# A transformer kernel on one core: two table entries move the next quad's transposition, queries' and keys' products one place earlier

## The chip, the core and the metric

The kernel runs on one core of a Trainium2 chip. A core has five engines with a queue each: TensorE (PE, matrix products and transpositions, weights loaded by PEld), VectorE (DVE), ScalarE (ACT), GpSimd (POOL) and SyncE (SP, which starts transfers). Each queue runs in order; semaphores tie them together. The metric is the device time of one launch in microseconds, the median of several runs. Before the change it is 1951.7 us (three runs, 1947.8 to 1954.19).

## The reference

Four layers follow each other on `x` of shape 32 x 128 x 128 (32 sequences of 128 tokens with 128 channels), each a cross attention on `ctx` (77 keys) and a feed-forward part. Three of the cross attentions have 16 heads of width 8 and project their input, and so does the self attention in the first layer's feed-forward part. All four have this form, with their own weights:

```python
q = split_heads(layernorm(x) @ Wq + bq)
k = split_heads(ctx @ Wk + bk)          # self attention: of the normed x, 128 keys, causal
v = split_heads(ctx @ Wv + bv)
attn = softmax(einsum('bhqd,bhkd->bhqk', q, k) / sqrt(8))
x = x + (merge_heads(attn @ v) @ Wo + bo)
```

The rest (a dense mixture of eight experts, a routed mixture of sixteen, an int8 linear layer, a masked attention with a linear layer) is not touched by the change.

## The kernel before

The work runs in eight phases one after the other: L0x, L0s, L0m, L1x, L1a, L1b, L2x, L3. The change concerns the four **projecting attention stages**: L0x, L1x and L2x (77 keys) and L0s (128 keys, the self attention). L2x also gathers, while it runs, the outputs of the routed experts on POOL and adds them on DVE; L0s also selects largest scores for a later mask on DVE.

A stage goes through eight **quads** g = 0 to 7, of four sequences each; a sequence in a quad is an **element** u = 0 to 3. For each element PE computes the scores twice: once with queries in rows (`scores`, L1889, in two halves, from which DVE takes maxima, L1196), and once with keys in rows (`scores_t`, L1908 and L1911), with the maxima taken off. In between the maxima are transposed (`maxima_t`, L1897, PE) and copied to `mT` (L795, ACT). ACT then takes the exponential (L882), PE multiplies with the values (`values`, L1925), one element behind, and DVE divides (L1212, L1216).

Each quad g also prepares quad g+1, in five **front steps** that all use one PSUM bank, `bankA`, one after the other:

- `t`: four transpositions of the normed input `xn` (L1689, PE), then ACT copies them to `nT` (L766, in L0s L768). They wait for `normed` (POOL wrote `xn`, L588 and L590) and `vtmp_done` (DVE has emptied bankA).
- `q`: the queries' product (L1860, PE, 512 columns), evacuated by ACT (L780). It waits for `nT`.
- `k`: the keys' product (L1865, PE, 308 columns, 512 in L0s), evacuated by ACT in four instructions, one for each place of a head in its group (L788). It waits for the queries' evacuation.
- `o`: the output product of quad g-1 (L1876, PE). It waits until the keys are evacuated (`kx_done`) and the last quotient of quad g-1 is there.
- `v`: the values' product of quad g+1 (L1870, PE), then DVE takes it (L1188, L1190), and POOL spreads it (L622, L624).

The table `slots` says where they stand: (u, 1) is right behind `maxima_t` of element u, ahead of its `scores_t`; on ACT, behind the copy of `mT` and ahead of the exponential. (u, 2) is at the end of element u, behind `values`; on ACT, behind the exponential. PE's loop is written out; ACT, DVE and POOL run quads 1 to 6 in loops. In quad 0 there is no `o`, in quad 7 no `t`, `q`, `k`, `v`. DVE and POOL do not read the places of `t`, `q` and `k`.

Of the kernel before, what the change touches and what calls it, by code (L numbers as in the profile page):

```python
# [59 lines left out]


def slots(p):
    return dict(t=(0, 2), q=(1, 1), k=(1, 2), o=(2, 1), v=(3, 1))


class Signal:
# [24 lines left out]
def program(nc, a, out):  # L91
    ctx = ExitStack()
    with ctx:
# [668 lines left out]
        def _(act):  # L762
# [105 lines left out]
            def tiled_body(p):  # L868
                keys, at = ATT[p]["keys"], slots(p)

                def body(g, par, more, behind):
                    for u in range(U):
                        tiled_maxima(p, g, u)
                        if more:
                            for what in "tq":
                                if at[what] == (u, 1):
                                    tiled_evac(p, g + 1, 1 - par, what)
                            if at["k"] == (u, 1):
                                tiled_evac(p, g + 1, 1 - par, "k", range(PER))
                        act.wait_ge(*st_ps.at(p, g, u + 1))  # L880
                        act.wait_ge(*pv_ps.at(p, g, u - 1) if behind or u else pv_ps.at(p, 0, 0))
                        act.activation(pt2[0:keys, u % 2, :], ps[0:keys, 0:GROUPS, :].rearrange("k b n -> k (b n)"), ACT.Exp,  # L882
                                       scale=8.0 ** -0.5).then_inc(exp_done.sem, 1)
                        if more:
                            for what in "tq":
                                if at[what] == (u, 2):
                                    tiled_evac(p, g + 1, 1 - par, what)
                            if at["k"] == (u, 2):
                                tiled_evac(p, g + 1, 1 - par, "k", range(PER))
                return body  # L890
# [131 lines left out]
        def _(dve):  # L1022
# [150 lines left out]
            def tiled_body(p):  # L1173

                keys, at = ATT[p]["keys"], slots(p)
                bias = bvo[:, int(p[1]) % 2]

# [508 lines left out]
        def _(pe):  # L1686
# [153 lines left out]
            def tiled(p):  # L1840

                keys, layer, own, at = ATT[p]["keys"], int(p[1]), p == "L0s", slots(p)
                vx, qt = tiled_room(p)
                w, ksrc = (wself, nT) if own else (wx[layer], cq)
# [354 lines left out]
```

## Time and profile before

| | us |
|---|---|
| median of three runs | 1951.7 |
| profiled execution | 1957.33 |
| its span, first to last instruction | 1955.5 |
| PE busy in it | 1613.4 (83%) |
| DVE, ACT, POOL busy | 1281.9, 747.3, 536.0 |
| mean granted clock of PE | 0.874 of full speed |

The profile shows one execution. The granted clock has two levels, 1.00 (2.4 GHz) and 0.50 (1.2 GHz); a mean in between means that both occurred. A timeline row gives start, duration, engine, line, operation, what it writes and reads, a count of merged instructions and, in brackets, the idle time ahead of it with the instruction that ended it. A windows row gives a stretch, its length, the busy time of PE, PEld, DVE, ACT and POOL with their instructions, the mean granted clock of PE, the DMA share and GB/s. Start times in the text are microseconds from the span's start.

### The profile page before, as it was taken

What the parts mean: (1) busy time and instruction counts of PE and PEld (TensorE: products, weight loads), DVE (VectorE), ACT (ScalarE), POOL (GpSimd) and SP (SyncE); (2) the same over time, 40 slices, a digit from 0 to 9 for tenths busy, and PEclk for the clock granted to TensorE, in tenths of its full rate; (3) what the DMA queues carried; (4) which work ended last, traced back from release to release, by engine and by line L of the source; (5) the groups of instructions that cost most, each with busy time, mean ns of one, the idle gap of its engine ahead of it and who ended that gap; (6) DMA issues with size and microseconds to landing.
All of it is one profiled execution on the core that took longest, in us unless ns stands there. A gap on an engine that the chain in (4) does not pass through costs nothing. (4 is left out here: it accounts for less than half of the span.)

```text
span 1955.5 us, 59010 instructions
## 1 busy us (share of the span) xinstructions
PE 1613.4 (83%) x22633; PEld 1130.2 (58%) x22633; DVE 1281.9 (66%) x5688; ACT 747.3 (38%) x1177; POOL 536.0 (27%) x704
## 2 busy tenths in 40 slices
PE   4999959998997999878999756579638989589995
PEld 2666624554555667655666544457415666467774
DVE  2556527787877998973565555569825776658863
ACT  2444413332324666553444222224213444244441
POOL 2111022211101333332221144410245451324433
PEclk9899958998998999985999766789857999789997
DMA  7200000000000000010000000035400000000000
GB/s 205 77 3 3 3 1 8 9 9 11 13 8 17 21 21 21 21 38 1 3 3 3 2 26 26 15 102 151 119 22 25 11 14 3 2 2 8 13 13 17
DMA packets 66733, 52.17 MB, mean 27 GB/s; under 512 B 6603, under 2 KB 59243, under 8 KB 66339
## 3 DMA queue, kind: packets, MB, share of 16 engines
q1 hardware_dynamic: 61219, 41.27, 7.5%
q0 software_dynamic: 4096, 6.86, 1.2%
q8 instruction: 180, 2.95, 0.6%
q14 instruction: 86, 0.70, 0.1%
q10 hardware_dynamic: 1152, 0.39, 0.1%
HBM read 33.26 MB, written 16.78 MB: 26 GB/s over the span
## 5 line engine op out<-in xcount | busy, mean ns | idle before, releaser
L1196 DVE TENSOR_REDUCE nm<-ps 128x8 f32<-128x616 f32 (+1 forms) x256 | 230.8, 902 | 246.4 <-PE ps L1889 239.8
L882 ACT ACTIVATE pt<-ps 77x2048 f32<-77x2048 f32 (+1 forms) x128 | 239.9, 1874 | 268.4 <-PE ps L1911 268.4
L1889 PE MATMUL ps<-arena 32*128 32x308 f32 (+1 forms) x1024 | 240.2, 548 | 27.5 <-DVE nm L1196 27.3
L1489 DVE MATCH_REPLACE8 arena<-top,arena 128x77 f32<-128x77 f32 x1024 | 214.7, 223 | 0.0
L1908 PE MATMUL ps<-arena 32*77 32x128 f32 (+1 forms) x4096 | 196.0, 309 | 16.2 <-ACT mT L795 16.2
L1908 PEld LDWEIGHTS ps<-arena 32*77 32x77 f32 (+1 forms) x4096 | 141.9, 170 | 62.8 <-ACT mT L795 34.5
L1212 DVE RECIPROCAL rcd<-ps 128x128 f32<-128x128 f32 x128 | 122.2, 955 | 53.0 <-PE ps L1925 50.7
L1491 DVE MAX8 top<-arena 128x8 f32<-128x77 f32 x1024 | 156.6, 223 | 0.1
L1925 PEld LDWEIGHTS ps<-pt,arena 77*32 77x32 f32 (+1 forms) x4096 | 107.9, 113 | 73.2 <-issue 72.3
L1925 PE MATMUL ps<-pt,arena 77*32 77x128 f32 (+1 forms) x4096 | 143.9, 283 | 6.9 <-DVE arena L1216 6.9
L1925 PE MATMUL ps<-pt,onesx 77*32 77x128 f32 (+1 forms) x4096 | 142.9, 282 | 0.0
L1996 PEld LDWEIGHTS ps<-arena 128*128 128x128 f32 x1024 | 126.1, 195 | 28.1 <-issue 28.1
L1889 PEld LDWEIGHTS ps<-arena 32*128 32x128 f32 x1024 | 84.7, 202 | 88.4 <-issue 74.2
L1911 PE MATMUL ps<-mT,rsel 32*77 32x128 bf16 (+1 forms) x2048 | 126.5, 227 | 0.0
L1996 PE MATMUL ps<-arena 128*128 128x128 f32 x1024 | 126.4, 278 | 0.0
L1925 PEld LDWEIGHTS ps<-pt,onesx 77*32 77x32 f32 (+1 forms) x4096 | 120.5, 114 | 0.8
L539 POOL TENSOR_SCALAR veps<-mv 128x4 f32<-128x4 f32 x64 | 12.4, 194 | 392.2 <-DVE mv L1032 390.7
L1689 PE MATMUL ps<-ident,xn 128*128 128x128 f32 x208 | 40.2, 325 | 94.9 <-POOL xn L590 69.3
L795 ACT ACTIVATE mT<-ps 128x128 bf16<-128x128 bf16 x128 | 35.7, 279 | 215.3 <-PE ps L1897 215.3
L624 POOL COPY arena<-arena 77x128 f32<-77x128 f32 (+1 forms) x96 | 23.8, 289 | 301.1 <-PE ps L1925 173.1
L842 ACT ACTIVATE pt<-ps 77x1024 f32<-77x1024 f32 x64 | 65.2, 1018 | 81.5 <-PE ps L1787 81.5
L1689 PEld LDWEIGHTS ps<-ident,xn 128*128 128x128 f32 x208 | 26.4, 162 | 110.9 <-issue 77.2
(268 smaller groups left out, 3164.1 us busy)
## 6 DMA issues: line engine op xcount, KB each, us to landing
arena<-aw_in SPq DMA_DIRECT2D x32, 308.0 KB, 3.0
to_experts<-zrow SPq DMA_DIRECT2D x1, 5120.0 KB, 26.8
arena<-to_experts SPq DMA_DIRECT2D x16, 320.0 KB, 3.2
of_experts<-arena SPq DMA_DIRECT2D x16, 320.0 KB, 2.7
arena<-ctx_in SPq DMA_DIRECT2D x2, 1232.0 KB
x_out<-x SPq DMA_DIRECT2D x8, 256.0 KB, 2.3
arena<-w_gate_in SPq DMA_DIRECT2D x16, 88.0 KB, 2.1
arena<-w_up_in SPq DMA_DIRECT2D x16, 88.0 KB, 2.1
```

What stands on the lines that cost most here:

```text
L842: act.activation(to[:, u % 2, :], ps[0:SC, bank:bank + 2, :].rearrange("k b n -> k (b n)"), ACT.Exp).then_inc(done.sem, 1)
L882: act.activation(pt2[0:keys, u % 2, :], ps[0:keys, 0:GROUPS, :].rearrange("k b n -> k (b n)"), ACT.Exp, scale=8.0 ** -0.5).then_inc(exp_do ...
L1196: dve.tensor_reduce(nm[:, u, half * 2 * PER:(half + 1) * 2 * PER].rearrange("q (b h) -> q b h", b=2), ps[:, GROUPS:GROUPS + 2, 0:PER * key ...
L1212: dve.reciprocal(rcd[:], bankB[:, S:2 * S]).then_inc(rc_done.sem, 1)
L1489: last = dve.match_replace(dst[:, i, :], top8[:, i, :], src[:, i, :], SEEN)
L1491: last = dve.max(top8[:, i, :], src[:, i, :])
L1689: last = pe.transpose(dst[:, u * 128:(u + 1) * 128], src[:, u, :], ident[:])
L1889: last = pe.matmul(ps[:, GROUPS + b, 0:PER * keys], qt[par][rows(j), u * S:(u + 1) * S], of_keys(par)[rows(j), u].rearrange("c i k -> c (i ...
L1908: pe.matmul(ps[0:keys, j, i * S:(i + 1) * S], of_keys(par)[rows(j), u, i, :], qt[par][rows(j), u * S:(u + 1) * S], start=not own, stop=False)
L1911: last = pe.matmul(ps[0:keys, j, i * S:(i + 1) * S], rsel[rows(j), i:i + 1].to_broadcast([ROWS, keys]), mT[rows(j), u % 2, :], start=False ...
L1925: last = pe.matmul(bankB[rows(j), part * S:(part + 1) * S], onesx[0:keys, i, :] if part else vx[par][0:keys, u, h, :], pt2[0:keys, u % 2, ...
L1996: last = pe.matmul(psT[1][:, e % 2, u * D:(u + 1) * D], hT[:, e % 2, k, u * S:(u + 1) * S], w2[:, 2 * e + k, :], start=k == 0, stop=k == 1)
```

## The change

Two entries of the table change, one constant each for `t`, `q` and `k`; no instruction is added or removed.

```diff
 def slots(p):
-    return dict(t=(0, 2), q=(1, 1), k=(1, 2), o=(2, 1), v=(3, 1))
+    return dict(t=(0, 1), q=(0, 2), k=(1, 1), o=(2, 1), v=(3, 1))
```

In PE's queue, in the written-out quad 0 of L0x, elements 0 and 1 read as follows. First what stood between the scores of element 1 and the weighted values that end element 1 before (L1925), with what each row waits for:

```order
L1897 MATMUL ps<-identb,mpad 128x128 [waits exp_done,mpad_done]
L1860 MATMUL ps<-nT,wx 128x512 [waits nT_done]
L1908 MATMUL ps<-arena 77x128 [waits exp_done,mT_done]
...
L1925 MATMUL ps<-pt,arena 32x128 [waits v_done,aT_done,exp_done]
L1925 MATMUL ps<-pt,arena 32x128 x15
L1925 MATMUL ps<-pt,onesx 32x128 x16
L1865 MATMUL ps<-cq,wx 128x308 [waits cq_done,qf_done]
L1889 MATMUL ps<-arena 128x308 [waits max_done,kx_done]
```

The same element after the change:

```order
L1897 MATMUL ps<-identb,mpad 128x128 [waits exp_done,mpad_done]
L1865 MATMUL ps<-cq,wx 128x308 [waits cq_done,qf_done]
L1908 MATMUL ps<-arena 77x128 [waits exp_done,mT_done]
...
L1925 MATMUL ps<-pt,arena 32x128 [waits v_done,aT_done,exp_done]
L1925 MATMUL ps<-pt,arena 32x128 x15
L1925 MATMUL ps<-pt,onesx 32x128 x16
L1889 MATMUL ps<-arena 128x308 [waits max_done,kx_done]
```

The keys' product (L1865) has moved from behind the weighted values to the place of the queries' product (L1860), which has moved to the end of element 0, where the four transpositions (L1689) were; these now stand right behind L1897 of element 0.

In ACT's queue, elements 0 and 1 of the same quad (mT is the copy of the transposed maxima, pt the exponential, nT the transposed input, arena the queries at L780 and the keys at L788):

```order
 L795 ACTIVATE mT<-ps 128x128
-L882 ACTIVATE pt<-ps 77x2048
-L766 ACTIVATE nT<-ps 128x512
-L795 ACTIVATE mT<-ps 128x128
-L780 ACTIVATE arena<-ps,bqk 128x512
-L882 ACTIVATE pt<-ps 77x2048
-L788 ACTIVATE arena<-ps,bkm,gmask 128x4x77 x4
+L766 ACTIVATE nT<-ps 128x512
+L882 ACTIVATE pt<-ps 77x2048
+L780 ACTIVATE arena<-ps,bqk 128x512
+L795 ACTIVATE mT<-ps 128x128
+L788 ACTIVATE arena<-ps,bkm,gmask 128x4x77 x4
+L882 ACTIVATE pt<-ps 77x2048
```

The evacuation of the keys (L788) has moved from behind the exponential of element 1 to ahead of it, and so no longer stands ahead of the next copy of mT.

## Rows read from the trace of the kernel before

**Rows 1.** Windows, quads 1 to 6 of L0x, L0s, L1x and L2x.

```profile
71.99:223.83 151.84, 141.02 (x3051) 103.93 (x3049) 92.09 (x203) 71.27 (x84) 24.68 (x52) 0.98 0.01 3
328.17:560.65 232.48, 218.22 (x3242) 124.00 (x3241) 184.74 (x819) 75.98 (x84) 38.78 (x65) 0.96 0.04 10
927.35:1080.36 153.01, 142.45 (x3050) 105.32 (x3048) 92.36 (x203) 71.28 (x84) 33.55 (x51) 0.97 0.01 3
1498.36:1663.79 165.43, 150.04 (x3050) 110.45 (x3049) 116.04 (x288) 71.25 (x84) 74.63 (x108) 0.93 0.04 11
```

**Rows 2.** Timeline of PE in L0x, quad 2, elements 1 and 2.

```profile
102.44 0.23 PE L1897 MATMUL ps<-identb,mpad 128*128 128x128 bf16 x1
...
103.53 0.46 PE L1908 MATMUL ps<-arena 32*77 32x128 f32 x8
...
107.30 0.79 PE L1865 MATMUL ps<-cq,wx 128*128 128x308 f32 x2
108.01 0.79 PE L1889 MATMUL ps<-arena 32*128 32x308 f32 x4
108.73 0.23 PE L1897 MATMUL ps<-identb,mpad 128*128 128x128 bf16 x1
110.28 1.16 PE L1876 MATMUL ps<-wx,arena 128*128 128x128 f32 x8 [1.31 <-ACT arena L788]
111.37 0.46 PE L1908 MATMUL ps<-arena 32*77 32x128 f32 x8
```

**Rows 3.** Timeline of ACT in the same two elements.

```profile
103.73 0.69 ACT L780 ACTIVATE arena<-ps,bqk 128x512 f32<-128x512 f32 x1 [0.74 <-PE ps L1860]
...
104.95 1.87 ACT L882 ACTIVATE pt<-ps 77x2048 f32<-77x2048 f32 x1 [0.54 <-PE ps L1911]
...
108.12 2.11 ACT L788 ACTIVATE arena<-ps,bkm,gmask 128x308 f32<-128x308 f32 x4 [1.29 <-PE ps L1865]
```

**Rows 4.** Timeline of PE in L0x, quad 3, element 0.

```profile
121.39 0.23 PE L1897 MATMUL ps<-identb,mpad 128*128 128x128 bf16 x1
...
122.06 0.46 PE L1908 MATMUL ps<-arena 32*77 32x128 f32 x8 [0.44 <-ACT mT L795]
...
125.83 0.66 PE L1689 MATMUL ps<-ident,xn 128*128 128x128 f32 x4
126.41 0.79 PE L1889 MATMUL ps<-arena 32*128 32x308 f32 x4
```

**Rows 5.** Timeline of POOL: the input of the next transposition finished, three quads.

```profile
44.18 1.04 POOL L590 TENSOR_TENSOR xn<-xn,rstd 128x512 f32<-128x512 f32 x1 [0.18 <-POOL xn L588]
...
103.39 1.04 POOL L590 TENSOR_TENSOR xn<-xn,rstd 128x512 f32<-128x512 f32 x1 [0.18 <-POOL xn L588]
...
1549.39 1.04 POOL L590 TENSOR_TENSOR xn<-xn,rstd 128x512 f32<-128x512 f32 x1 [0.18 <-POOL xn L588]
```

**Rows 6.** Timeline of PE in L0x, quad 7 (no front steps), element 2.

```profile
233.99 0.23 PE L1897 MATMUL ps<-identb,mpad 128*128 128x128 bf16 x1
...
235.09 0.46 PE L1908 MATMUL ps<-arena 32*77 32x128 f32 x8
```

**Rows 7.** Windows: element 2 of quads 2 and 3 of L0x; quads 1 and 2 of L2x.

```profile
108.73:115.86 7.13, 5.82 (x132) 4.52 (x131) 3.22 (x6) 3.54 (x6) 0.00 (x0) 1.00 0.01 2
133.43:142.16 8.73, 7.41 (x132) 5.72 (x130) 3.13 (x6) 3.53 (x5) 0.00 (x0) 0.80 0.01 2
...
1498.36:1529.25 30.89, 29.13 (x511) 21.56 (x509) 17.84 (x44) 11.88 (x14) 12.93 (x20) 0.78 0.06 16
1529.25:1555.03 25.78, 23.14 (x510) 16.90 (x509) 20.06 (x53) 11.87 (x14) 16.23 (x23) 1.00 0.06 17
```

**Rows 8.** Timeline of PE in L0s, quad 2, element 2.

```profile
384.76 1.71 PE L1876 MATMUL ps<-wself,arena 128*128 128x128 f32 x8 [1.22 <-ACT arena L788]
```

**Rows 9.** Timeline of PE in quad 0 of L0x and of L2x, element 0.

```profile
40.95 0.29 PE L1897 MATMUL ps<-identb,mpad 128*128 128x128 bf16 x1
...
1472.57 1.40 PE L1889 MATMUL ps<-arena 32*128 32x308 f32 x4 [15.05 <-DVE nm L1196]
```

## The prediction

> **What bounds the kernel now.** I read the windows of the four stages first, then PE's and ACT's timelines through one quad, then POOL's. The chain of waits follows only the last stage, L3, which the change does not touch, so it says nothing here. In quads 1 to 6 of each stage, 24 quads in all, PE is busy 90% of the time or more (151.84 us with 141.02 busy in L0x, 232.48 with 218.22 in L0s, 153.01 with 142.45 in L1x, 165.43 with 150.04 in L2x), and DVE, ACT and POOL are far from it, DVE in L0s (184.74) being the nearest [rows 1]. So a quad lasts as long as PE's queue, and the question is where PE stands still.
>
> It does so in one place in every quad. In element 2 the maxima are transposed at 108.73, and then `o` waits 1.31 us for ACT's evacuation of the keys; the first product of `scores_t` starts only at 111.37, 2.64 us after the transposition [rows 2]. The evacuation starts at 108.12, since the keys' product ended element 1 only just before, and takes 2.11 us [rows 3]. In L0s the same wait is 1.22 us [rows 8]. Element 1 pays 1.09 us for `q` in that slot (102.44 to 103.53) and 0.71 us for `k` at its end (107.30 to 108.01) [rows 2]. Element 0 has an idle 0.44 us in the slot, waiting for mT, and pays 0.58 us for `t` at its end (125.83 to 126.41) [rows 4].
>
> There is a second price. In every second quad or so the granted clock is half speed right behind that wait: element 2 then takes 8.73 us at a mean clock of 0.80, against 7.13 us at 1.00 [rows 7], 1.6 us more. I count eleven such quads of the 24, and one worse, quad 1 of L2x (30.89 us at 0.78, against 25.78 for the next) [rows 7].
>
> **The change part by part**, for the 18 quads with 77 keys and the 6 of L0s.
>
> (A) `o` no longer waits. The keys' product now runs a half element earlier, so its evacuation is over before `o`. What the slot of element 2 costs then is seen where nothing stands ahead of `o`: in quad 7 it takes 1.10 us (233.99 to 235.09) [rows 6] against 2.64, so 1.54 us go. In L0s the wait is 0.09 shorter, so 1.45. 18 x 1.54 + 6 x 1.45 = 36.4 us.
>
> (B) `k` leaves the end of element 1: 18 x 0.71, and in L0s, where it has 512 columns as `q` has, about 1.02 (q's slot of 1.09 less 0.07 that the transposition takes in it): 12.8 + 6.1 = 18.9 us.
>
> (C) `k` takes q's slot in element 1. It waits for the queries' evacuation, which ends at 103.73 + 0.69 = 104.42, 1.91 us after `q` began [rows 2, 3]. Between `q` and `k` PE now has q's own 1.02, half a score (0.72, 108.01 to 108.73) and the transposition: 1.80. So `k` waits some 0.15 us, and the slot is about 0.07 + 0.15 + 0.71, say 1.0, against 1.09: 18 x 0.1 = 1.8 us. In L0s both have 512 columns and nothing changes.
>
> All front steps share one PSUM bank, which is why each must wait for the evacuation of the one before. The Trainium skill ("Perfetto Trace Analysis", section Matmuls) asks that independent groups rotate through banks so that an evacuation lies under the next group; by that rule the change puts `k` closer to the evacuation it must wait for and the price is this 0.15 us, 2.7 us in all. The row of the wait before the change, 1.31 us, is the same dependence one step further on, so rule and row differ only in which wait is the longer, and the sum stays.
>
> (D) `q` takes t's place at the end of element 0: 1.02 against 0.58, 24 x 0.44 = 10.6 us lost. The queries' evacuation now stands there ahead of the next copy of mT as nT's copy did (0.69 against about 0.6); half a score covers it.
>
> (E) `t` goes into the slot of element 0. That slot is 0.67 us with nothing in it, because mT's copy must come back (121.39 to 122.06) [rows 4]; `t` at 0.58 fits inside. Cost nothing. The cover is the copy; if it were gone, 24 x 0.58 = 14 us. nT's copy on ACT lies ahead of the exponential, which waits for over 1.2 us of `scores_t` anyway.
>
> (F) On ACT the keys' evacuation now stands ahead of exponential 1, and behind that exponential PE's transposition of maxima 2. From the transposition of maxima 1: `k` starts at 0.2, the evacuation 0.82 later (107.30 to 108.12) and ends at 3.1, the exponential (1.87) at 5.0. Without it the exponential would start at 2.4 (1.0 and the 1.42 from 103.53 to 104.95). PE arrives at maxima 2 at 1.0 + 5.20 (103.53 to 108.73) - 0.71 = 5.5. So 0.7 us of delay is absorbed with 0.5 to spare [rows 2, 3]. DVE and POOL keep their order; SP is not passed.
>
> (G) The clock. All falls that I counted in quads 1 to 6 stand behind the wait of `o`. With that wait gone I take the eleven falls (11 x 1.6 = 17.6) and the 5.1 of quad 1 in L2x as gone: 22.7 us.
>
> (H) Quad 0 of each stage. There `t` comes before its input is ready: in L0x `xn` is finished at 45.22 [rows 5], while maxima 0 are transposed at 40.95 [rows 9]. Before, PE did `scores_t` and half a score meanwhile; now both stand behind `t`. They start some 4.7 us later (45.2, plus 1.1 for `t` at half speed, against 40.95 + 0.67), and the rest of the quad gives back k's 0.71 and about 1 us of the slot in element 2: +3 us. L1x has the same shape, +3. L0s norms twice ahead of its `t`, which I estimate at twice the delay, +5. In L2x DVE holds PE up for 15.05 us behind `t` anyway [rows 9], so the delay is hidden and the gains stay: -2. In all +9 us.
>
> From quad 1 on the input is early: in L0x it is done at 104.43, and `t` may now start at 121.45, 17 us later; in L2x at 1550.43 against 1555.1, 4.7 us [rows 4, 5, 7], of which a shorter quad (about 2 us) leaves 2.7.
>
> Sum: -36.4 - 18.9 - 1.8 + 10.6 - 22.7 + 9 = -60.2 us. Against the profiled execution (1957.33, span 1955.5) that is 1897.1; it stands 5.6 us over the median of the runs, so on the median's scale 1951.7 - 60 = **1891 us**, 3.1% faster. A difference of 0.3% (6 us) is about what a measurement of this kernel tells from none.
>
> **The rivals.**
>
> 1. The clock falls all the same, elsewhere in the quad, for example behind `k`'s short wait or, in L2x, behind the score that waits for DVE. Then G goes: 1891 + 23 = 1914. For it: quad 0 of the stages runs at half speed for long stretches without a single long wait in a quad. Against: all eleven falls stand behind the 1.3 us wait, and waits of 0.44 us, which every quad has too, have none behind them.
>
> 2. POOL becomes late in L2x, where its round with eight gathers has only 2.7 us to spare after the change. If it holds the quads at their old length, L2x gives nothing: its share of the sum is about 21 us (6 x 1.91 of A to D, 3 x 1.6 + 5.1 of G), so 1912.
>
> 3. The exponential is exposed behind the keys' evacuation. Priced in full, 2.11 us in 18 quads and, with 512 columns, about a third more in 6, that is 38 + 17 = 55 us: 1946, no measurable change. Against it speaks the working of F: only 0.7 us is delayed, and PE has 0.5 more than that to do. It decides if PE's work between (half scores and `values`, 4.5 us) shrinks by half a microsecond, or ACT is later by as much. The Trainium skill ("PSUM — Partial Sum Buffer", section Engine vs sequencer instructions) says that ScalarE's queue is strictly first in, first out and that matmuls complete in program order; by that rule alone nothing can pass the evacuation and the time is this rival's. In the rows the queries' evacuation already stands ahead of exponential 1 (103.73 to 104.42) and that exponential starts at 104.95, 0.54 us after it [rows 3]: the order is kept, yet only what outlasts PE's own work is paid.
>
> 4. Slower. `t` now heads the quad, and everything in PE's queue, `scores_t` of element 0 with the exponential behind it, is queued behind `normed`. If POOL's `xn` came in every quad as late after maxima 0 as in quad 0 of L0x, 4.3 us, all 28 quads would pay it: 28 x 4.3 = 120 us, less the 9 of H already counted: 1891 + 111 = 2002. It decides from the point where `xn` is ready over 2 us after maxima 0 in most quads. The rows give 17 us of lead in L0x and 4.7 in L2x, so it is unlikely.
>
> 5. The table does not act, or another engine takes the place of every microsecond: 1952.
>
> **How the numbers follow.** Forecast 0.73 (1891), rival 1 0.14 (1914), rival 2 0.06 (1912), rival 3 0.02 (1946), rival 5 0.02 (1952), rival 4 0.03 (2002). Faster by over 0.3%: 0.73 + 0.14 + 0.06 = 0.93; same: 0.04; slower: 0.03. The range: below, H may cost nothing (-9) and the stages' first quads, which run at half speed, may find full speed sooner (L2x and L1x some 6 us): 1876. Above it takes in rivals 1 and 2 and a little of H: 1918.
>
> **What would show it.** In the profile after: no wait of `o` (L1876) for the keys (L788); element 2 of L0x 5.6 us long and a quad of 22.8 us instead of 24.7; L0s 35 instead of 36.8; the clock at 1.00 through quads 1 to 6; `t` (L1689) with no wait from quad 1 on; a longer element 0 in the quads 0. It would be wrong if PE waits in element 2 for the exponential (L882) ahead of L1897, if L1689 waits for POOL in L2x, or if the clock rows stay at 0.94 to 0.98.

## The result and the profile after

The changed kernel takes **1865.79 us** (median of four runs, 1860.84 to 1879.68) against 1949.75 for the kernel before beside it (four runs, 1946.11 to 1954.19): a ratio of 0.9581, 95% interval 0.9543 to 0.9619. That is faster, as forecast, but by 84 us and not by 60, and 10 us below the lower end of the range. The profiled execution spans 1862.9 us against 1955.5, 92.6 less. Two executions of variants below (1910.07 us of quad0_old, and 1987.39 of tq_only, whose profile it is) took over 1.5% longer than the fastest of their kernel, and the ratios leave them out.

The busy times and the clock's row of the page after; in the last, each digit is the granted clock in a fortieth of the span, in tenths of full speed:

```profile
PE 1551.5 (83%) x22633; PEld 1089.9 (59%) x22633; DVE 1278.5 (69%) x5688; ACT 747.5 (40%) x1177; POOL 537.1 (29%) x704
...
PEclk9999959999998999997999766689858999699997
```

The instructions are the same in number; PE's busy time fell by 62 us all the same, because fewer of its products ran at half speed (the granted clock stands at half for 374 us of this span, and for 494 of the one before).

The windows of quads 1 to 6 of the four stages, after (columns as in [rows 1]: stretch, length, busy PE, PEld, DVE, ACT, POOL, clock, DMA share, GB/s):

```profile
70.94:208.48 137.54, 136.78 (x3050) 100.79 (x3049) 91.68 (x203) 71.13 (x84) 24.69 (x52) 1.00 0.01 3
313.29:528.22 214.93, 210.43 (x3243) 119.62 (x3241) 185.41 (x819) 76.03 (x84) 38.86 (x65) 0.99 0.04 11
884.06:1020.70 136.64, 136.64 (x3051) 100.80 (x3049) 91.94 (x203) 71.25 (x84) 33.59 (x51) 1.00 0.01 3
1429.94:1572.30 142.36, 137.61 (x3050) 100.80 (x3049) 115.65 (x288) 71.25 (x84) 74.96 (x108) 1.00 0.05 12
```

Against [rows 1] these are 14.30, 17.55, 16.37 and 23.07 us shorter, 71.3 in all; the terms A to D and G had said 69.2 (by stage about 14.7, 17.0, 16.3 and 21.4). In L1x PE is now busy for all of its 136.64 us. The waits of PE in the first of these windows come to half a microsecond in 137.54 (engine, line, what it waited for: total, times, longest):

```profile
PE ps L1865 <- ACT arena L780: 0.3, 1, 0.3
PE ps L1889 <- DVE nm L1196: 0.2, 1, 0.2
```

PE's timeline in L0x, quad 2, elements 1 and 2, the place of [rows 2]:

```profile
100.27 0.23 PE L1897 MATMUL ps<-identb,mpad 128*128 128x128 bf16 x1
100.48 0.79 PE L1865 MATMUL ps<-cq,wx 128*128 128x308 f32 x2
101.20 0.46 PE L1908 MATMUL ps<-arena 32*77 32x128 f32 x8
...
104.96 0.79 PE L1889 MATMUL ps<-arena 32*128 32x308 f32 x4
105.68 0.23 PE L1897 MATMUL ps<-identb,mpad 128*128 128x128 bf16 x1
105.75 1.11 PE L1876 MATMUL ps<-wx,arena 128*128 128x128 f32 x8
106.79 0.46 PE L1908 MATMUL ps<-arena 32*77 32x128 f32 x8
```

`o` (L1876) starts 0.07 us after the transposition, with no idle time in brackets where [rows 2] had 1.31. The slot of element 2 is 1.11 us (105.68 to 106.79). ACT in the same place, to be read beside [rows 3]:

```profile
99.74 0.69 ACT L780 ACTIVATE arena<-ps,bqk 128x512 f32<-128x512 f32 x1 [1.72 <-PE ps L1860]
...
101.30 2.11 ACT L788 ACTIVATE arena<-ps,bkm,gmask 128x308 f32<-128x308 f32 x4 [0.49 <-PE ps L1865]
103.29 1.87 ACT L882 ACTIVATE pt<-ps 77x2048 f32<-77x2048 f32 x1
```

The keys' evacuation (L788) now stands ahead of the exponential (L882), which follows it with no gap and ends at 105.16; PE reaches the next maxima at 105.68, 0.52 later.

The rest of the gain lies where I had put a loss, in quad 0 of each stage:

| quad 0 of | before, us | after, us | forecast of the difference | measured |
|---|---|---|---|---|
| L0x | 31.04 | 29.78 | +3 | -1.3 |
| L0s | 43.21 | 42.62 | +5 | -0.6 |
| L1x | 36.25 | 26.93 | +3 | -9.3 |
| L2x | 48.99 | 41.57 | -2 | -7.4 |
| sum | | | +9 | -18.6 |

With 71.3 from quads 1 to 6 and 2.7 from the phases around, that is the 92.6 us. How quad 0 comes to this is seen best in L1x. The windows of its elements 0 to 3, before:

```profile
891.10:898.06 6.96, 6.36 (x63) 4.01 (x61) 3.33 (x16) 4.03 (x4) 5.95 (x9) 0.50 0.00 0
898.06:909.87 11.81, 11.81 (x127) 7.17 (x125) 3.20 (x6) 4.05 (x6) 3.46 (x5) 0.50 0.01 3
909.87:919.43 9.56, 8.75 (x123) 6.26 (x121) 3.10 (x6) 2.93 (x4) 0.00 (x0) 0.50 0.01 2
919.43:927.35 7.92, 7.92 (x131) 6.29 (x130) 3.23 (x7) 2.15 (x2) 0.45 (x1) 0.68 0.01 2
```

and after:

```profile
857.13:868.17 11.04, 6.74 (x65) 4.08 (x63) 4.05 (x16) 4.72 (x5) 9.44 (x13) 0.60 0.00 0
868.17:873.44 5.27, 5.27 (x123) 3.82 (x123) 2.53 (x5) 4.14 (x6) 0.00 (x0) 1.00 0.01 3
873.44:878.52 5.08, 4.71 (x123) 3.54 (x121) 3.10 (x7) 2.15 (x2) 0.00 (x0) 1.00 0.02 3
878.52:884.06 5.54, 5.54 (x132) 4.34 (x130) 3.71 (x8) 2.15 (x2) 0.45 (x1) 1.00 0.01 3
```

Element 0 is 4.08 us longer: the delay of H is there. Elements 1 to 3 run at full clock, where before they ran at half until 924.5, well into element 3, and take 15.9 us for 29.3. Over the four stages element 0 lost 12.8 us (5.3, 3.4, 4.1, 0.0) and elements 1 to 3 gained 31.4.

### The profile page after: what moved, and what is told of

The parts are those of the page before. It is cut to its first block and busy times, and to the rows that moved or that the text cites. A ratio compares the mean times of both kernels' runs of the same rounds, so it can differ in the third digit from the quotient of the medians.

```text
span 1862.9 us, 59010 instructions
## 1 busy us (share of the span) xinstructions
PE 1551.5 (83%) x22633; PEld 1089.9 (59%) x22633; DVE 1278.5 (69%) x5688; ACT 747.5 (40%) x1177; POOL 537.1 (29%) x704
## 5 line engine op out<-in xcount | busy, mean ns | idle before, releaser
L882 ACT ACTIVATE pt<-ps 77x2048 f32<-77x2048 f32 (+1 forms) x128 | 239.9, 1875 | 185.0 <-PE ps L1911 185.0
L1889 PE MATMUL ps<-arena 32*128 32x308 f32 (+1 forms) x1024 | 230.5, 527 | 22.6 <-DVE nm L1196 22.6
L1908 PE MATMUL ps<-arena 32*77 32x128 f32 (+1 forms) x4096 | 179.9, 292 | 4.4 <-ACT mT L795 4.4
L1908 PEld LDWEIGHTS ps<-arena 32*77 32x77 f32 (+1 forms) x4096 | 132.1, 157 | 41.1 <-ACT mT L795 19.5
L1925 PEld LDWEIGHTS ps<-pt,arena 77*32 77x32 f32 (+1 forms) x4096 | 104.7, 110 | 69.5 <-issue 69.0
L1925 PE MATMUL ps<-pt,arena 77*32 77x128 f32 (+1 forms) x4096 | 139.2, 277 | 6.9 <-DVE arena L1216 6.9
L1925 PE MATMUL ps<-pt,onesx 77*32 77x128 f32 (+1 forms) x4096 | 135.6, 273 | 0.0
L1689 PE MATMUL ps<-ident,xn 128*128 128x128 f32 x208 | 38.9, 318 | 115.0 <-POOL xn L590 89.2
L1889 PEld LDWEIGHTS ps<-arena 32*128 32x128 f32 x1024 | 80.5, 192 | 89.2 <-issue 76.4
L1911 PE MATMUL ps<-mT,rsel 32*77 32x128 bf16 (+1 forms) x2048 | 121.4, 217 | 0.0
L1925 PEld LDWEIGHTS ps<-pt,onesx 77*32 77x32 f32 (+1 forms) x4096 | 114.9, 110 | 0.1
L1689 PEld LDWEIGHTS ps<-ident,xn 128*128 128x128 f32 x208 | 26.4, 161 | 123.3 <-issue 72.8
```

Source lines behind the costliest of these rows:

```text
L1689: last = pe.transpose(dst[:, u * 128:(u + 1) * 128], src[:, u, :], ident[:])
L1889: last = pe.matmul(ps[:, GROUPS + b, 0:PER * keys], qt[par][rows(j), u * S:(u + 1) * S], of_keys(par)[rows(j), u].rearrange("c i k -> c (i ...
L1908: pe.matmul(ps[0:keys, j, i * S:(i + 1) * S], of_keys(par)[rows(j), u, i, :], qt[par][rows(j), u * S:(u + 1) * S], start=not own, stop=False)
L1911: last = pe.matmul(ps[0:keys, j, i * S:(i + 1) * S], rsel[rows(j), i:i + 1].to_broadcast([ROWS, keys]), mT[rows(j), u % 2, :], start=False ...
L1925: last = pe.matmul(bankB[rows(j), part * S:(part + 1) * S], onesx[0:keys, i, :] if part else vx[par][0:keys, u, h, :], pt2[0:keys, u % 2, ...
```

## Experiments

No kernel leaves work out or changes it; where idle products are added, nothing reads them. Line numbers in the variants' rows are up to three higher. A time is a median, the ratio is to the kernel before beside it.

**1. How steady is quad 0?** Both kernels once more, unchanged.

> The kernel before, unchanged, for a second profile of its quads 0. Theory A (the clock in quad 0 follows from the order of the work): quads 0 of L0x, L0s, L1x and L2x last about 31, 43, 36 and 49 us again, L1x again at half speed through elements 0 to 2, and quads 1 to 6 again show about eleven falls of the clock behind the wait of o. Theory B (chance of one execution): a quad 0 differs by 5 us or more from the first profile.

> The changed kernel, unchanged, for a second profile. Theory A: quads 0 again 30, 43, 27 and 42 us, quads 1 to 6 without a fall of the clock, 1866 us. Theory B: a quad 0 differs by 5 us or more, and the time by as much.

Measured: 1947.98 and 1866.59 us. Quads 1 to 6 came back within 0.2 us in the changed kernel (137.54, 215.08, 136.64, 142.38). The kernel before again has its falls behind `o`, thirteen of them. Quad 0 of the changed kernel gave 27.13, 43.10, 26.93, 41.62; that of the kernel before 27.46, 43.20, 36.25, 45.15. So in the kernel before L0x and L2x vary by some 4 us between two executions (in the changed kernel L0x by 2.7, L2x not), too much for theory A and less than the 5 us of theory B, and the pair differs by 13.3 us here and by 18.6 above, both times to the other side than H.

**2. Quad 0 apart from the rest.** `slots` is asked with the quad's number; quad 0 gets one row of places, the others the other.

```diff
-def slots(p):
+def slots(p, g=1):
+    if isinstance(g, int) and g == 0:
+        return dict(t=(0, 2), q=(1, 1), k=(1, 2), o=(2, 1), v=(3, 1))
     return dict(t=(0, 1), q=(0, 2), k=(1, 1), o=(2, 1), v=(3, 1))
...
                 def beside(g, par, more, behind, now):
+                    at = slots(p, g)
```

> The new places in quads 1 to 7, the old ones in quad 0 of each stage. The prediction's term H (quad 0 costs 9 us under the new places): 9 us under the changed kernel, about 1857 us. Rival, read from the profiles (quad 0 gains 18.6 us under the new places, by an earlier rise of the clock): 18 to 19 us over the changed kernel, about 1884 us.

> The new places in quad 0 of each stage alone, the old ones elsewhere. Term H: 9 us over the kernel before, about 1959 us. Rival: 18 to 19 us under it, about 1931 us. If the earlier rise depends on what follows in quad 1, neither.

Measured: 1880.68 us (ratio 0.9582, 0.9544 to 0.9620) with the old places in quad 0 alone, 1944.38 (0.9950, 0.9929 to 0.9971) with the new places in quad 0 alone. H had said 9 us faster than the changed kernel and 9 slower than the one before. The first came out 10 us above the changed kernel (1875.82 without the run of 1910.07, against 1865.79), the second 9 us below the one before (1953.48 beside it). By its ratio the first can't be told from the changed kernel (0.9581), so it was measured again beside the changed kernel on one chip, in six runs each:

> The changed kernel as it is, once more, for a closer mean beside the next two: 1862 to 1872 us by the median. The quads 0 add up to some 139 to 141 us.

> New places in quads 1 to 7, old places in quad 0, beside the changed kernel on the same chip. What is asked is the price of the new places in quad 0 in the time, not in one profile. By term H as I put it (delay of t for xn, the clock left out): 9 us faster than the changed kernel. If what the clock does in quad 0 decides, and it rises earlier and does not fall back in element 2 under the new places: 5 to 15 us slower, and wider in its runs.

Measured: 1865.85 (1860.91 to 1867.06) against 1876.88 (1872.53 to 1895.21). No run of the one reaches into the other; the ratios to the kernel before are 0.9573 (0.9538 to 0.9608) and 0.9638 (0.9599 to 0.9677). The new places in quad 0 are worth 11.0 us; H had priced them at +9. In these two profiles the quads 0 add up to 141.70 and 161.37 us: by the new places element 0 again +12.8, element 1 -11.2, element 2 -14.8, element 3 -6.5. The second profile is of a run of 1895.21 us, so its 19.7 us are more than the 11.0 of the medians.

**3. Which part brings the gain of quads 1 to 6?** The change moves three entries of the table (not two, as the title has it). Here one part of them alone, in all quads.

```diff
-    return dict(t=(0, 1), q=(0, 2), k=(1, 1), o=(2, 1), v=(3, 1))
+    return dict(t=(0, 1), q=(0, 2), k=(1, 2), o=(2, 1), v=(3, 1))
```

> Only transposition and queries' product move up (t in the slot of element 0, q at its end); the keys' product stays at the end of element 1. My account (terms A, B and G belong to the keys' product alone): the wait of `o` for the keys' evacuation stays at about 1.3 us and the falls of the clock behind it stay; in a 77-key quad the slot of element 1 gains about 0.4 us and the end of element 0 loses 0.44, so quads 1 to 6 stay near 153 us in L0x and 232 in L0s. Only what quad 0 gains by the new places remains: about 1940 us against 1950 before. Rival (moving t and q is worth something by itself, so that the keys' evacuation is only part of the cause): quads 1 to 6 of L0x at 148 us or less, 1925 or less.

Measured: 1964.23 us (ratio 1.0067, 1.0039 to 1.0095), slower than before. In quads 1 to 6 L0s and L1x take 232.76 and 151.27 us, as the account had it, and PE waits at `o` as before:

```profile
952.33 0.23 PE L1897 MATMUL ps<-identb,mpad 128*128 128x128 bf16 x1
953.88 1.16 PE L1876 MATMUL ps<-wx,arena 128*128 128x128 f32 x8 [1.32 <-ACT arena L788]
```

But L0x takes 160.31 us there and L2x 181.11, 8.5 and 15.7 more than in [rows 1]: the half speed of quad 0 lasts into their quad 1 (31.7 us in both), and in L2x the clock falls again where scores wait for DVE. Nor did quad 0 gain what I had expected of it; it takes 36.27, 45.81, 33.34 and 54.93 us, and in L2x the clock comes up only 71 us behind the first maxima. This profile is of the run of 1987.39 us, 23 above the median, so it can't say where the median's 13 us over the kernel before lie. My expectation missed by 24 us; like the prediction it took the clock of quad 0 as settled, but that this makes the miss is not shown.

```diff
-    return dict(t=(0, 1), q=(0, 2), k=(1, 1), o=(2, 1), v=(3, 1))
+    return dict(t=(0, 2), q=(1, 1), k=(1, 1), o=(2, 1), v=(3, 1))
```

> Only the keys' product moves up, into the slot of element 1 directly behind the queries' product; transposition and queries' product stay. Between q and k PE has now nothing, so k must wait for the queries' evacuation (about 0.87 us) and the slot of element 1 grows by about 1.6 us; the end of element 1 loses 0.71 and the slot of element 2 1.54: about -0.7 us in a 77-key quad, -0.5 in L0s, some -15 us in all without the clock. If the falls of the clock come from the wait of 1.3 us ahead of `o`, they go too (another -20): about 1913 us. If the falls come with any wait of PE of about 1 us, they stay behind `k`: about 1935 us. Where quad 0 ends up is open by some 10 us.

Measured: 1916.87 us (0.9824, 0.9775 to 0.9874) against 1913 expected. Quads 1 to 6 take 145.09, 225.71, 144.69 and 156.13 us, with no fall of the clock in L0x and L1x, where the kernel before had two and three. PE waits ahead of the keys' product, for the queries' evacuation:

```profile
99.51 0.23 PE L1897 MATMUL ps<-identb,mpad 128*128 128x128 bf16 x1
99.58 1.09 PE L1860 MATMUL ps<-nT,wx 128*128 128x512 f32 x2
101.54 0.79 PE L1865 MATMUL ps<-cq,wx 128*128 128x308 f32 x2 [0.86 <-ACT arena L780]
```

This is the wait that the places of `q` and `t` take away in the changed kernel. It comes in every quad (5.2 us in six, in each stage) and no fall follows it; the two falls left in quads 1 to 6 stand in element 0 of quad 4 of L0s and of L2x, where a score has waited 3.2 and 1.3 us for DVE. So A, B and G belong to the keys' product, and `q` and `t` move to make room for it: worth nothing alone, and in L0x 7.5 us beside it (145.09 against 137.54).

**4. Do the falls come from the idle wait?** The places of before, with products that nobody needs in PE's queue ahead of the wait.

```diff
                     if behind and at["o"] == now:
                         if more:
+                            for _ in range(5):
+                                pe.matmul(ps[:, 1, :], identb[:], identb[:].unsqueeze(1).to_broadcast([S, PER, S]), start=True, stop=True)
                             pe.wait_ge(*kx_done.at(p, g + 1, 1))
```

> The places of before, with five idle products of 512 columns put into PE's queue ahead of the wait of `o`, so that PE works through most of the 1.3 us instead of standing still (nothing of the computation changes). If the half-speed stretches of quads 1 to 6 come from that idle wait, as term G has it: no fall in quads 1 to 6 of the 77-key stages, element 2 at 7.1 to 7.3 us in every quad, about -20 us: 1930. If the falls have another cause: about as many as before (11 to 15), 1950 or a little more.

Measured: 1934.90 us (0.9913, 0.9889 to 0.9938). PE's timeline, L0x, quad 2, element 2:

```profile
105.03 0.23 PE L1898 MATMUL ps<-identb,mpad 128*128 128x128 bf16 x1
105.10 1.24 PE L1955 MATMUL ps<-identb 128*128 128x512 bf16 x5
106.58 1.16 PE L1877 MATMUL ps<-wx,arena 128*128 128x128 f32 x8 [0.24 <-ACT arena L789]
107.67 0.46 PE L1909 MATMUL ps<-arena 32*77 32x128 f32 x8
```

The slot is as long as before, 2.64 us (105.03 to 107.67), and yet the kernel is 16.5 us faster: element 2 takes 7.12 us in every quad of L0x and L1x, where [rows 7] show 7.13 and 8.73 in turn. That is term G by itself: waiting in that place costs more than its length. Against [rows 1] quads 1 to 6 are 3.2, 4.9 and 4.8 us shorter in L0x, L0s and L1x, 12.9 in all, where G's eight falls of 1.6 had said 12.8. In L2x they are 1.2 longer (166.65 us at 0.92): no fall begins behind `o` there either, but two begin in element 0 of quads 2 and 4, where a score has waited 0.9 and 1.3 us for DVE. The rest of the 16.5 us lies outside quads 1 to 6, where nothing was changed: the quads 0 add up to 148.2 us here, to 159.5 and 152.1 in the two profiles of the kernel before. The Trainium skill ("Perfetto Trace Analysis", section Matmul Optimizations) says that the matmul engine scales its power with how much it is used, so that matmuls should run back to back; this run agrees: with 18 waits filled and not removed L0x, L0s and L1x are 12.9 us shorter.

**5. Quad 0 at full clock?** The changed kernel with such idle products in PE's waits at each stage's start and ahead of `t` in quad 0, and the same with old places in quad 0, where none stand ahead of `t`.

```diff
+WARM = dict(L0x=(8, 12), L0s=(18, 24), L1x=(12, 16), L2x=(60, 24))
+BETWEEN = dict(t=0, q=2, k=2, v=6)
...
                 def front(g, what):
+                    if what == "t" and g == 1:
+                        fill(WARM[p][1])
...
+                fill(WARM[p][0])
                 for what in "tqkv":
+                    fill(BETWEEN[what])
                     front(0, what)
                 scores(0, 0, 0, 0)
+                fill(2)
                 scores(0, 0, 0, 1)
+                fill(2)
```

> The changed kernel with idle products of 512 columns in PE's waits at the start of each of the four stages and in quad 0 ahead of t, so that PE does not stand still there (nothing of the computation changes). Where idle PE lets the clock fall, quad 0 now runs at 1.00 or nearly; elements 1 to 3 of L0x 16 us (5.3 + 5.1 + 5.5), 16 in L2x. Against the changed kernel: some 5 us less in L0x, 10 in L2x, up to 5 in the stages' fronts ahead of maxima 0: about 1850. If the clock of quad 0 does not follow PE's idle time: no gain, 1866 or a little more for the added products.

> As the kernel with idle products, but quad 0 of each stage keeps the old places (none of the idle products ahead of its t, which waits for nothing there). Both kernels then run quad 0 at full clock, so what is left between them is the order alone. By term H (the new places delay quad 0 by the wait of t for xn) the old places' quad 0 is shorter: about 3 us in L0x and L1x each, 5 in L0s, so about 8 us faster than the kernel with idle products and new places. If what the clock did was the whole of the difference and the rest of the quad gives the delay back, the two are within 3 us. If the new places are better at equal clock also: this one is 8 us or more slower.

Measured: 1858.89 (1856.30 to 1865.09) and 1860.47 us (1859.32 to 1863.96), 1.6 apart. With PE kept at work up to quad 0 the 11 us between the two orders are gone, so they were no property of the order alone. The price of H at equal clock stays open: neither profile has its quads 0 wholly at full speed, and the two differ in where they are at half (L0x 37.53 us in the one, L1x 31.71 in the other). Only L1x under the new places ran wholly at 1.00, in 25.92 us.

Beside the changed kernel on one chip:

> The changed kernel with idle products in PE's waits at the stages' starts and in quad 0 ahead of t (the same as the one measured at 1858.89, now beside the changed kernel on one chip). If the gain of some 7 us is real, its median stays 5 to 9 us under the changed kernel's and its profile shows fewer half-speed microseconds between the stages (13.7 against 39.8 ahead of L0s); if it came from the other chip, the two are within 3 us.

Measured: 1854.06 us (1851.78 to 1858.88) against 1865.85, 11.8 less, with no overlap of the runs; 0.9524 of the kernel before (0.9489 to 0.9559). It beats both kernels. The stretch between L0x's quad 6 and the first maxima of L0s, first in the changed kernel, then in this one:

```profile
209.21:271.40 62.19, 37.96 (x589) 23.13 (x587) 23.48 (x65) 12.76 (x14) 8.19 (x13) 0.69 0.01 1
```

```profile
205.50:261.34 55.84, 40.85 (x620) 24.62 (x619) 23.44 (x65) 12.76 (x14) 7.19 (x11) 0.88 0.01 2
```

That is 6.35 us; the starts of L0x (3.3), L1x (4.9) and L2x (1.7) give the rest. Its quads 0 add up to 142.99, 1.3 more than those of the changed kernel: the gain was larger than the 5 to 9 us expected, and it lies ahead of quad 0 and not in it.

**6. Which part acts in quad 0?** New places in quads 1 to 7, one part alone in quad 0.

```diff
     if isinstance(g, int) and g == 0:
-        return dict(t=(0, 2), q=(1, 1), k=(1, 2), o=(2, 1), v=(3, 1))
+        return dict(t=(0, 2), q=(1, 1), k=(1, 1), o=(2, 1), v=(3, 1))
```

> New places in quads 1 to 7; in quad 0 only the keys' product has its new place, transposition and queries' product the old ones (elements 0 as short as before, no wait of scores_t behind t). If the gain of quad 0 comes from the wait of `o` that goes: no fall of the clock in element 2 of any quad 0 (5.1 to 5.9 us each), L0x 27.9, L0s 42.6, L2x 44.8, and L1x 27.5 or 36.2 according to where the clock rises: sum 143 to 152, 1866 to 1876 us. If it comes from the earlier rise that goes with t's new place: L1x at half speed up to some 33 us behind its first maxima, sum 151, 1876 us or more.

```diff
     if isinstance(g, int) and g == 0:
-        return dict(t=(0, 2), q=(1, 1), k=(1, 2), o=(2, 1), v=(3, 1))
+        return dict(t=(0, 1), q=(0, 2), k=(1, 2), o=(2, 1), v=(3, 1))
```

> New places in quads 1 to 7; in quad 0 only transposition and queries' product have theirs, the keys' product stays at the end of element 1, and `o` waits for its evacuation. If that wait makes the fall: element 2 of quad 0 at 9.8 to 10.7 us in most stages, L0x 31 to 36, L0s 45.8, L1x 33.3 although its clock rises 9 us behind the first maxima, L2x 43 to 55: sum 153 to 170, 1880 to 1895 us. If t's and q's places are what helps: sum about 141, 1866 us.

Measured: 1882.51 us (1870.70 to 1891.78, ratio 0.9663, 0.9602 to 0.9724) and 1889.58 (1885.18 to 1900.28, 0.9674, 0.9648 to 0.9699). So neither part alone in quad 0 can be told by its ratio from the old places (0.9638, above), and transposition and queries' product alone have the highest median of the four; only with both does the kernel lie below the old places (0.9573). The parts don't simply add up.

My texts above speak of `o` in quad 0, which is wrong: quad 0 has no `o`. What stands still there is `scores_t`, for the copy of mT that is queued on ACT behind the keys' evacuation. PE's timeline of the kernel with old places in quad 0 (quad0_old_five), L0x, element 2:

```profile
56.83 0.23 PE L1900 MATMUL ps<-identb,mpad 128*128 128x128 bf16 x1
58.54 0.46 PE L1911 MATMUL ps<-arena 32*77 32x128 f32 x8 [1.49 <-ACT mT L797]
...
59.16 0.48 PE L1911 MATMUL ps<-arena 32*77 32x128 f32 x8
59.41 0.35 PE L1914 MATMUL ps<-mT,rsel 32*77 32x128 bf16 x4
59.52 0.69 PE L1911 MATMUL ps<-arena 32*77 32x128 f32 x8
```

The eight score products go from 0.46 to 0.69 us within a microsecond of the wait: the clock has fallen. With the keys' product moved (quad0_k) the same place reads

```profile
57.90 0.23 PE L1900 MATMUL ps<-identb,mpad 128*128 128x128 bf16 x1
58.49 0.46 PE L1911 MATMUL ps<-arena 32*77 32x128 f32 x8 [0.37 <-ACT mT L797]
```

and no fall follows. Over all profiles of this study: where the keys' product has its old place in quad 0 (eight kernels or repeats of four stages, 32 quads), the clock fell in element 2 in 13 of them, and in six it had not come up by then; where it is moved (32 quads), it fell in none, and in three it had not come up. So of the quads 0 that reached element 2 at full speed 13 of 26 fell back, and none of 29 with the keys' product moved. That is the mechanism of G once more, in the quad that G left out. Where the clock first comes up in quad 0 is the other half. In L1x, by the granted clock, behind the first maxima: 8.9, 8.9 and 8.8 us in the three profiles of the changed kernel; 33.4 and 33.4 in the two of the kernel before, but 12.4 in one and 33.4 in the other profile of old places in quad 0. It is not simply `t`'s new place that brings it up early: in L2x quad 0 is still at half speed 46.9 us behind the first maxima with the same places (quad0_new_only) and 47.7 with `t` and `q` alone moved (quad0_tq), against 28.1 and 29.9 in the kernel before and 27.2 to 27.4 in the changed one. Why it waits through 33 us of almost unbroken products there (34.84 us busy of 36.25 in L1x before, by the sum of the four windows above) was not settled by these runs.

## Why the prediction was right, and where it was wrong

- **What bounds the kernel**, right: PE's queue, and its one wait per quad. With the wait gone PE is busy 99 and 100% of quads 1 to 6 in L0x and L1x, and a quad of L1x takes 22.76 us (forecast 22.8); in L0s it takes 34.9 to 35.2 (35) in all but quad 4 (39.5), where PE waits 3.1 us for DVE.
- **(A)**, right: no wait of `o`, slot 1.11 us against 1.10.
- **(B), (C), (D), (E)**, right: quad 2 of L0x is 22.75 us. The slot of element 1 is 0.93 or 0.94 us in 15 of the 18 quads with 77 keys (1.03, 1.03 and 1.27 in the others): the sum of 0.07, 0.15 and 0.71 that I had rounded up to 1.0. In the rows above `k` starts 0.21 us behind the transposition, 0.05 after the queries' evacuation ends (100.43), where `q` had started 0.07 behind it. By the rule on banks of the Trainium skill ("Perfetto Trace Analysis", section Matmuls) that I had weighed there, `k` would pay for its nearness to the evacuation; the trace agrees, at these 0.14 us, and once in L0x 0.3 more. Transposition (L1689) has no wait from quad 1 on, and rival 2 did not come. PE's timeline of L2x, quad 2, element 0, after:

```profile
1452.70 0.23 PE L1897 MATMUL ps<-identb,mpad 128*128 128x128 bf16 x1
1452.77 0.61 PE L1689 MATMUL ps<-ident,xn 128*128 128x128 f32 x4
...
1455.64 0.79 PE L1889 MATMUL ps<-arena 32*128 32x308 f32 x4 [0.89 <-DVE nm L1196]
```

  `t` starts 0.07 us behind the maxima; what holds the quad up (23.86 us for 22.76 in L1x) is a score that waits for DVE.

- **(F)**, right, spare and all: 0.52 us forecast as 0.5. ACT takes the exponential strictly behind the evacuation, as the page on PSUM in the Trainium skill has it ("PSUM — Partial Sum Buffer", section Engine vs sequencer instructions), and still rival 3 cost nothing, for PE had work for longer.
- **(G)**, right in its mechanism: no fall is left behind `o`. One is left in quads 1 to 6, in L0s where PE waits 3.1 us for DVE (0.99 in its window). It stands in all sixteen profiles; in the kernel before (446.64 to 453.46) I had not counted it. So rival 1 did not come in the three profiles of the changed kernel, but that owes something to luck: a fall behind a score that waits for DVE in L2x, which the rival named, stands in eight of the sixteen profiles, three of them with the new places in quads 1 to 6, at 3 to 5 us. By itself, with the wait filled (experiment 4), G measured 12.9 us for 12.8 in three stages and nothing in L2x, where the forecast had 9.9.
- **(H)**, wrong, and this step alone makes the miss: +9 us forecast, -18.6 in the profile, -11.0 in the time. What it said of the delay in L0x is exact. PE's timeline of quad 0 of L0x, after:

```profile
41.16 0.29 PE L1897 MATMUL ps<-identb,mpad 128*128 128x128 bf16 x1
45.48 1.11 PE L1689 MATMUL ps<-ident,xn 128*128 128x128 f32 x4 [4.03 <-POOL xn L590]
46.52 0.72 PE L1908 MATMUL ps<-arena 32*77 32x128 f32 x8
```

`scores_t` starts 5.36 us behind the maxima (41.16 to 46.52); before it was 0.66 (from 40.95 [rows 9] to 41.61): 4.7 later, as worked out; it is 4.7 in L1x too, and 8.5 in L0s, where I had estimated twice as much. What failed is the half sentence "the rest of the quad gives back k's 0.71 and about 1 us of the slot in element 2". It priced elements 1 to 3 as if their clock were given, although I had written that these quads run at half speed, and although G had just shown that the wait which the change removes costs a fall as well. Rival 1 even says that quad 0 has no "single long wait"; it has one, of nearly the same length and for the same evacuation on ACT. PE's timeline of quad 0 of L0x, element 2, in the kernel before:

```profile
55.46 0.23 PE L1897 MATMUL ps<-identb,mpad 128*128 128x128 bf16 x1
57.17 0.46 PE L1908 MATMUL ps<-arena 32*77 32x128 f32 x8 [1.48 <-ACT mT L795]
57.45 0.28 PE L1911 MATMUL ps<-mT,rsel 32*77 32x128 bf16 x4
57.51 0.68 PE L1908 MATMUL ps<-arena 32*77 32x128 f32 x8
```

The granted clock is at half from 57.52 on, for 10.24 us, and L2x has the same behind the same wait. So G was owed in quad 0 too; and the clock came up sooner. The three elements gave back 31.4 us over the four stages, not some 2 a stage: 9.3 of it in the elements 2 of L0x and L2x, where the wait and the fall behind it are gone, and 13.4 in L1x, where the clock came up at 8.9 us and not at 33.4. The first is shown by the variants (13 of 26 against none of 29); the cause of the second stays open. I had named "full speed sooner" as the range's lower side and put 6 us on it; the step is out by 27.6 us in the profile and by 20 in the time (9 and 11.0).

On the profile's own scale: 60.2 forecast, 92.6 measured; 27.6 of the 32.4 between are H, 2.1 are A to G, 2.7 the phases around.

## What to carry to other kernels

Where PE is the bound and its clock has two levels, price a wait twice: its length, and the half-speed stretch that follows it in some executions. Both go when the wait goes, in a stage's first round as well, so a term for a first round needs the clock of that round, element by element. And moves that make room for each other are one change: here `t` and `q` alone made the kernel 0.7% slower, `k` alone 1.8% faster, all three 4.2%.

## What the runs showed of the hardware that was not expected

- Five products of 512 columns that nobody reads, 1.24 us in a wait of 1.31, took 0.9% off the time of the kernel before (1951.44 to 1934.90), and such products ahead of the four stages and in their quads 0 took 11.8 us off the changed kernel.
- The length of a wait does not tell by itself whether a fall follows: the wait of 0.86 us for the queries' evacuation (k_only) has none behind it in 24 quads, the 1.2 to 1.3 us ahead of `o` have one in twelve of 24 (kernel before). Scores that wait for DVE in quads 1 to 6 of L2x have one behind 5 of 42 waits of 0.87 to 0.99 us and behind 6 of 16 waits of 1.25 us, over all sixteen profiles.
- PE may stay at half clock through 33 us of nearly unbroken work (L1x, quad 0 of the kernel before, 891.10 to 924) and in another execution of the same places (quad0_old) come up after 12. The Trainium skill ("TensorE: Matmul & The Clock Gate", section Part 1: The HAM clock gate) says that the count of slow products at a start varies from run to run of one kernel; the three profiles of the changed kernel agree: of the 128 products of L1908 in quad 0 of L0x 64, 28 and 64 are slow, and the quad takes 29.78, 27.13 and 30.27 us.
